# Tokens in two halves: attention steps placed between the matmuls of the FFN tiles, gate by tanh, no loops

## The edit

The tokens are taken in two halves of four tiles. Each FFN becomes two passes, one for a half: passes (layer, half) in the order (0,0), (0,1), (1,0), (1,1). A pass has as many tiles as the layer's FFN had, each with half of the matmuls (6 gate, 6 up, 6 down, of 512 columns), so that the weights of every tile are loaded and split twice, 146 times in all. One PSUM bank holds gate, one up, two the sum.

- Attention of layer 0 goes tile by tile (all 16 heads of a tile) in place of head by head. The first 64 steps and 8 more scores stand alone ahead of the FFN (the projection, norm and transposition of the first two tiles stand among them, those of the next two among four bridging steps). The other 56 scores and 60 attends are put into 36 tiles of pass (0,0), one or two in a tile (`paced`, in a rhythm of 2, 1, 2). The projection and norm of the second half follow in the last tiles of that pass.
- Attention of layer 1 for the first half is put into pass (0,1), that of the second half into pass (1,0), as 8 pairs of heads from tile 6 on, one pair to a tile. The parts are no longer stacked through DRAM: scores are 12 matmuls of 32 rows and 256 columns for a pair, in which the two heads alternate (`scores1`); the values' matmuls of a tile's four heads stand together (`attend1`). DVE no longer divides; POOL does.
- Silu(g) is computed as g*(1 + tanh(g/2))/2: ACT does Tanh (`th`), DVE one more operation per tile, `s_g = (th + 1) * g`; the 1/2 is in the routing weights. The router's sigmoid is done by tanh too. The built program has one ACT_TABLE_LOAD, where that of before has six.
- In pass (0,0) POOL takes the low part of `h`, in the other passes DVE.
- The hardware loops are gone.

Core of the diff (an "s" is a step of layer 0's attention, "j" a tile of a pass, "p" a pair of layer 1's attention):

```diff
-        h_hi = sb("h_hi", [P, 2, T], F32R)
+        h_hi = sb("h_hi", [P, 2, HT], F32R)
...
-                act.activation(s_g[:, cut], bank(4 + n), ACT.Silu).then_inc(c["silu"], 1)
...
+        PASSES = ((0, 0), (0, 1), (1, 0), (1, 1))
...
+        LEAD = A_STEPS + LAG
+        BRIDGE = 4
+        QUIET = SHARED_TILES[0]
...
+        def paced():
+            s, out, j = LEAD + BRIDGE, LEAD + BRIDGE - LAG, QUIET
+            while out < STEPS:
+                n = 1 if j % 3 == 1 else 2
+                SC[j] = list(range(s, min(s + n, STEPS)))
+                n = len(SC[j]) or 2
+                AT[j] = list(range(out, min(out + n, STEPS)))
+                s, out, j = s + len(SC[j]), out + len(AT[j]), j + 1
+            return j
...
+        X0 = (None, 6, 6, None)
+        XE = X0[1] + PAIRS1 + 1
+        AFTER_X = XE + 1
...
+                def scores1(half, p):
...
+                    for m in range(2):
+                        for i, (q, k) in enumerate(((q_hi, k1_hi), (q_hi, k1_lo), (q_lo, k1_hi))):
+                            for u in range(2):
+                                at = (p % 2 * 2 + u) * HD1
+                                rows = slice(at, at + HD1)
+                                last = pe.matmul(bank(4 + u)[:, m * D:(m + 1) * D], q[rows, m * P:(m + 1) * P], k[rows, t, :],
+                                                 start=i == 0, stop=i == 2)
+                    last.then_inc(cx["scores"], 1)
...
+                def attend1(half, i):
...
+                    for k in range(2):
+                        for j in range(PER_TILE):
+                            at = slice(j * HD1, (j + 1) * HD1)
+                            last = pe.matmul(bank(7)[at, 0:D], ctxT[:, k, t * P + j * HD1:t * P + (j + 1) * HD1],
+                                             a1pT[:, (PER_TILE * t + j) % (2 * PER_TILE), k, :], start=k == 0, stop=k == 1,
+                                             skip_group_check=True)
+                    last.then_inc(cx["out_ps"], 1)
...
+                for s in range(S_RING):
+                    scores(s)
+                for s in range(LEAD):
+                    if s + S_RING < LEAD:
+                        scores(s + S_RING)
+                    if s == 39:
+                        o_transposed(0, 0)
+                    elif s == 43:
+                        project(0, 0)
+                    elif s == 51:
+                        x_transposed(0, 0)
+                    if s >= LAG:
+                        t, head = step_at(s - LAG)
+                        if head == 0 and t >= 1:
+                            pe.wait_ge(c2["osb"], t)
+                        at = head * HD0
+                        attend(s - LAG, bank(0)[:, at:at + HD0])
...
+                for f in range(len(PASSES)):
+                    for j in range(TILES[PASSES[f][0]]):
+                        gate(f, j)
+                        after_gate(f, j)
+                        up(f, j)
+                        after_up(f, j)
+                        if FIRST[f] + j > 0:
+                            down(FIRST[f] + j - 1)
+                        after_down(f, j)
...
+                    act.activation(th, bank(2), ACT.Tanh, scale=0.5).then_inc(cf["th"], 1)
+                    if f == 0:
+                        for s in SC.get(j - 1, [])[1:]:
+                            exp(s)
+                    weights_hi(g + 2)
+                    if f == 0:
+                        for s in SC.get(j, [])[:1]:
+                            exp(s)
...
+                        if 0 <= p < PAIRS1:
+                            exp1(half, p)
...
+                    act.wait_ge(cf["h"], g + 1)
+                    act.activation(h_hi[:, g % 2, :], h_f, ACT.Copy).then_inc(cf["h_hi"], 1)
...
+                    dve.wait_ge(cf["th"], g + 1)
+                    if g > 0:
+                        dve.wait_ge(cf["h"], g)
+                    dve.scalar_tensor_tensor(s_g, th, 1.0, bank(2), ALU.add, ALU.mult).then_inc(cf["sg"], 1)
+                    if f == 0:
+                        for s in SC.get(j, [])[:1]:
+                            row_max(s)
+                    if 0 <= p < PAIRS1:
+                        row_max1(f - 1, p)
+                    dve.wait_ge(cf["u_ps"], g + 1)
+                    if not is_shared(g):
+                        dve.tensor_tensor(u_c, bank(3), comb_p[:, cols(f % 2)], ALU.mult).then_inc(cf["uc"], 1)
+                    if 0 <= p - 1 < PAIRS1:
+                        turned1(f - 1, p - 1)
+                    if f == 0 and AT.get(j, []):
+                        out_group(AT[j])
...
+                        dve.wait_ge(*up_read(g))
+                        dve.tensor_tensor(h_f, s_g, u_c, ALU.mult).then_inc(cf["h"], 1)
+                    if f == 0:
+                        for s in SC.get(j, [])[1:]:
+                            row_max(s)
+                    beside_h(f, j)
+                    if f > 0:
+                        dve.wait_ge(cf["h_hi"], g + 1)
+                        dve.tensor_tensor(h_lo[:, g % 2, :], h_f, h_hi[:, g % 2, :].bitcast(F32),
...
+                        for s in SC.get(j - 1, [])[1:]:
+                            quantize(s)
...
+                    weights_lo(g + 2)
+                    if f == 0:
+                        for s in SC.get(j, [])[:1]:
+                            quantize(s)
+                        pool.wait_ge(cf["h_hi"], g + 1)
+                        pool.tensor_tensor(h_lo[:, g % 2, :], h_f, h_hi[:, g % 2, :].bitcast(F32),
+                                           ALU.subtract).then_inc(cf["h_lo"], 1)
...
```

More of the change, by code:

```diff
@@ L41 @@
 S_RING = 3
+TH = NT // 2
+HT = T // 2
 QMAX, PMAX = 127.0, 255.0
@@ L46 @@
 HEADS1, HD1 = 8, 32
+SCALE1 = HD1 ** -0.5
+PER_TILE = P // HD1
+PAIRS1 = TH * PER_TILE // 2
+A1_RING = 2
 EXPERTS = 32
@@ L582, in build, with norm_at, norm1_at, post_bank @@
-        wt = {layer: [sem(f"w_ld{layer}_{i}") for i in range(RING)] for layer in range(2)}
-        TILES = {0: a["wffn0"].shape[0], 1: a["wffn1"].shape[0]}
+        def norm_at(r, u):
+            return (0, 2, 6, 10)[r] + u
+        def norm1_at(half, u):
+            return (4, 8)[half] + u
+        def post_bank(r, u, stage):
+            return 1 if r == 0 else {"o": 4 + u, "y": 6 + u, "x": 4 + u, "route": 6, "score": 7}[stage]
+        def tile_of(r, u):
+            return r % 2 * TH + 2 * u
@@ L657, in _, with row_max @@
-                for s in range(STEPS):
-                    head, qt = divmod(s, NT)
+                step = Chain(dve, cn["dve"])
+                def row_max(s):
                     dve.wait_ge(c2["scores"], s + 1)
@@ L699, in split_hi @@
-        def split_hi(act, ps, done, scale=None, norm=None):
-            for u in range(KD * NH):
-                n, k, cut = unit(u)
-                if norm is not None and k == 0:
-                    for pair in ((0, 1, 2), (3,))[n]:
-                        norm(pair)
-                act.wait_ge(ps, u + 1)
-                act.activation(actT_hi[:, k, cut], bank(4 + u % 2), ACT.Copy,
-                               scale=scale[:, k:k + 1] if scale is not None else 1.0).then_inc(done, 1)
@@ L1342, in _columns @@
+                for f in range(len(PASSES)):
+                    for j in range(TILES[PASSES[f][0]]):
+                        tile(f, j)
 def _columns(w):
```

1380 lines of the change are left out of this document (754 added, 626 removed).

## What the kernel has to compute

```python
x = x + tanh(g_xattn[0]) * L0_xattn(layernorm(x), ctx, Wq, bq, Wkv, bkv, Wp, bp)  # 16 heads of 16, all 1024 keys
x = x + tanh(g_ffn[0])   * L0_ffn(layernorm(x), ...)     # 32 experts of 176, top 8 of 4 groups, + shared 352
x = x + tanh(g_xattn[1]) * L1_xattn(layernorm(x), ctx, ctx)  # per sequence: 8 heads of 32, 256 keys
x = x + tanh(g_ffn[1])   * L1_ffn(layernorm(x), ...)     # 32 experts of 96, top 6, + shared 192
# ffn, for every expert e:  acc += combine[:, e] * ((silu(x @ Wg[e]) * (x @ Wu[e])) @ Wd[e])
```

## Where the time went without the edit

| | |
|---|---|
| median of 3 runs | 1046.97 us |
| the profiled execution's own time | 1046.06 us |
| its span, first to last instruction | 1044.2 us |
| mean granted clock of TensorE | 0.898 of full speed |
| PE busy | 902.4 us (86%) |
| DVE / ACT / POOL busy | 622.9 / 510.1 / 359.8 us |

### Profiler output for the unedited kernel

One profiled execution on the slowest core, in us unless ns is written; L12 is line 12 of the kernel. 1 busy time (PEld: TensorE's weight loads), 2 busy tenths in 40 slices (PEclk: granted clock), 3 DMA queues, 4 the chain that ended last, 5 costly groups with the idle time before them and its releaser, 6 DMA issues. The chain is left out here.

```text
span 1044.2 us, 16604 instructions
## 1 busy us (share of the span) xinstructions
PE 902.4 (86%) x5931; PEld 685.3 (66%) x5972; DVE 622.9 (60%) x991; ACT 510.1 (49%) x886; POOL 359.8 (34%) x344
## 2 busy tenths in 40 slices
PE   5537677777686999999999999994996899999998
PEld 5534444444465888888888888883554688888886
DVE  5988878887457444444455444545785444544554
ACT  4537878787563333334333333333776433333332
POOL 3515667767456122222222222205224512222220
PEclk9868866666688999999999999996998899999999
DMA  5008999999711111111111111013541111111001
GB/s 179 2 0 172 172 174 178 185 172 182 127 46 46 31 45 45 45 49 56 46 45 45 45 45 45 15 61 110 161 133 29 48 31 46 45 53 52 30 1 41
DMA packets 162679, 79.20 MB, mean 76 GB/s; under 512 B 138561, under 2 KB 152769, under 8 KB 162625
## 3 DMA queue, kind: packets, MB, share of 16 engines
q1 hardware_dynamic: 162352, 77.97, 34.2%
q10 hardware_dynamic: 272, 0.52, 0.1%
HBM read 39.67 MB, written 5.24 MB: 43 GB/s over the span
## 5 line engine op out<-in xcount | busy, mean ns | idle before, releaser
L830 POOL TENSOR_TENSOR wlo<-wraw,whi 128x768 fp32r<-128x768 f32 x73 | 134.8, 1848 | 435.2 <-ACT whi L871 435.2
L915 DVE TENSOR_TENSOR kstack<-psum,comb_p 128x512 f32<-128x512 f32 x136 | 94.1, 692 | 283.8 <-PE psum L222 283.8
L220 PE MATMUL psum<-actT_hi,whi 128*128 128x512 f32 x584 | 233.7, 400 | 2.2 <-ACT comb_p L876 2.2
L222 PE MATMUL psum<-actT_hi,wlo 128*128 128x512 f32 x584 | 232.6, 398 | 0.0
L221 PE MATMUL psum<-actT_lo,whi 128*128 128x512 f32 x584 | 232.4, 398 | 0.0
L882 ACT ACTIVATE kstack<-psum 128x512 f32<-128x512 f32 x146 | 87.4, 599 | 201.6 <-PE psum L222 201.5
L662 DVE TENSOR_REDUCE nmax<-psum 128x1 f32<-128x1024 f32 x128 | 154.1, 1221 | 31.5 <-ACT e L638 16.9
L677 POOL TENSOR_SCALAR xn<-e 128x1024 f16<-128x1024 f32 x128 | 134.1, 1047 | 84.7 <-ACT e L638 45.3
L638 ACT ACTIVATE e<-psum,nmax 128x1024 f32<-128x1024 f32 x128 | 142.6, 1114 | 40.0 <-POOL xn L677 31.4
L889 ACT ACTIVATE h_hi<-kstack 128x512 fp32r<-128x512 f32 x146 | 91.7, 628 | 128.2 <-DVE kstack L920 122.2
L220 PEld LDWEIGHTS psum<-actT_hi,whi 128*128 128x128 f32 x584 | 110.9, 190 | 29.3 <-ACT comb_p L876 2.9
(11 more groups left out here) (187 smaller groups left out, 1078.5 us busy)
## 6 DMA issues: line engine op xcount, KB each, us to landing
wraw<-in_wffn SPq DMA_DIRECT2D x73, 384.0 KB, 3.1
parts_dram<-h_hi SPq DMA_DIRECT2D x8, 512.0 KB, 3.3
actT_hi<-parts_dram SPq DMA_DIRECT2D x24, 128.0 KB, 3.0
actT_lo<-parts_dram SPq DMA_DIRECT2D x24, 128.0 KB, 3.0
pT<-xn SPq DMA_TRANSPOSE x128, 3.5
ctxT<-in_ctxT SPq DMA_DIRECT2D x2, 512.0 KB, 4.9
x<-in_x SPq DMA_DIRECT2D x1, 1024.0 KB, 8.2
ctok<-in_ctx SPq DMA_DIRECT2D x1, 1024.0 KB, 10.8
```

The costliest lines, as they stand in the source:

```text
L220: pe.matmul(out, l_hi, r_hi, start=start, stop=False, **kw)
L222: return pe.matmul(out, l_lo, r_hi, start=False, stop=stop, **kw)
L830: pool.tensor_tensor(wlo[:, i, :], wraw[:, i, :], whi[:, i, :].bitcast(F32), ALU.subtract).then_inc(c["w_lo"], 1)
L915: dve.tensor_tensor(u_c[:, cut], bank(6 + n), comb_p[:, cut], ALU.mult).then_inc(c["uc"], 1)
```

## Timing with the edit

The edit saved 6.4% of the run time.

The changed kernel takes 980.44 us (median of 4 runs, 977.45 to 981.83), the kernel before 1047.2: a ratio of 0.9356, 95% interval 0.9331 to 0.9381. The prediction was 1002 us in a range of 955 to 1055; the time lies at the very edge of the likeliest case's own 980 to 1022. The profiled execution took 977.45 us, its span is 975.7 us, 23.7 less than the 999.4 of the sum.

A forecast was written before the change was run, and what follows sets the result against it. PE bounds the FFN stages, with room where it idles in layer 0's attention and the bridges. Terms 184.6 + 18 + 610.3 + 84.5 + 20 + 58 + 17 + 7 sum to 999.4, forecast 1002 us, range 955 to 1055.

The forecast's parts named there:

- the likeliest case: Whole kernel: the forecast case, 980 to 1022 us around a sum of 1002, given chance 0.48.
- a second bound: Paced tiles of pass (0,0): POOL needs 16.9 us for three tiles with waits, close behind PE's 18.2.
- The loop through the split: Tiles without attention: h_f waiting on POOL's split closes a loop of 4.4 us against PE's 4.18.
- Attention between the matmuls: Pass (0,0): 56 scores and 60 attends add 65.5 us, 57 plus 8.5 for second scores waiting on their bank.
- Pairs: Layer 1's attention in its FFN-paced tiles: 58 us, 47 for 16 tiles' scores, transposes and switching, the rest for values.
- PE at its floor: Rival, whole kernel: split slips into a gap, bridge and routing stop halve, score strips run side by side; 958 us, chance 0.20.
- Port and rest: Port loop 20 us (0.22 in 92 tiles without attention), plus 17 for norm, routing and sums in passes 2 to 4.
- Second half's projection to routing: First pass: projection, transposition and routing of the second half of the tokens on PE, 7 us.
- Bridge and ends: Bridge from the 64th attend to the first gate 18 us, bounds 11 and 22.3; tail at the kernel's end 7 us.
- POOL and DVE do block each other: Rival, tiles without attention: h_f and low part both meet a POOL instruction, 5.3 us a tile, 1085 us; chance 0.12.
- The clock did not fall: Rival, paced tiles: short attends lower the granted clock to 0.69, 68 us more, 1070 us; chance 0.07.
- Strips did not serialise: Rival, attention among matmuls: values one after the other (+22), 0.25 more a step for switching (+15), 1039 us; chance 0.13.

The follow-up runs named there:

- experiment 1: Changed kernel with the weights' high part taken ahead of tanh on ACT in passes 2 to 4, so POOL's split starts earlier: 981.57 us, ratio 0.9372.
- experiment 2: Changed kernel with up times routing weight written to a PSUM bank instead of SBUF in the last pass only: 975.9 us, ratio 0.931.
- experiment 6: Changed kernel with the gate by Silu on ACT in place of tanh and DVE's added operation: 1037.26 us, ratio 0.9922.
- experiment 5: Changed kernel with layer 1's scores of both heads in the same 32 rows and all four heads' values in the same 32 columns: 1008.23 us, ratio 0.9641.
- experiment 7: Changed kernel with the 60 attends within the first pass cut to 2 matmuls from 16: 980.36 us, ratio 0.9365.
- experiment 12: On top of experiment 11, one input of each stretched routing operation moved to a free PSUM bank: 965.81 us, ratio 0.923.
- experiment 11: Changed kernel with u_c in PSUM behind the routing of passes 2 to 4, plus the first pass's routing weights transposed later: 974.77 us, ratio 0.9317.
- experiment 3: Changed kernel with one head's six score matmuls of layer 1 together instead of alternating between two heads: 978.66 us.
- experiment 4: Changed kernel with one head's two value matmuls of layer 1 together instead of four heads in turn: 980.89 us.

## Afterwards

### Why the prediction was right, and where its sum was off

| term | predicted | measured | from |
|---|---|---|---|
| preparation | 82.9 | 82.9 | stages |
| lead, to the 64th attend | 101.7 | 102.7 | stages |
| bridge | 18 | 19.9 | stages |
| matmuls of the FFN | 610.3 | 610.3 | 146 x 4.18, taken as predicted; pure tiles reach 4.19 in experiments 1 and 2 |
| routing in the first pass | 12 | 11.0 | 208.03 to 231.60, less 3 x 4.18 |
| 56 scores, 60 attends | 65.5 | 55.4 | 205.91 - 36 x 4.18 |
| second half's projection to routing | 7 | 11.2 | 44.66 - 8 x 4.18 |
| pairs of layer 1 | 58 | 46.5 | 69.23 + 69.26 - 22 x 4.18 |
| loop at the port, and what else remains | 37 | 26.3 | the other rows, less 76 x 4.18 |
| ends | 7 | 9.4 | 2.5 + 11.04 - 4.18 |

Against the earlier trace rows the span is 68.5 us shorter. The attention of layer 0 went from 198.5 us to 102.7 + 55.4 (40.4 less), that of layer 1 from 70.6 to 46.5 (24.1 less). Everything else, the preparation and the FFN's matmuls aside, went from 81.9 to 77.8 us: what the bridges gave, the port, the routing and the norms took back. Two conditions carry the gain: with Silu's table loads 57 us of it would be gone (experiment 6), and with one strip 27.8, more than all of layer 1's share (experiment 5).

*What held.* The paced tiles are PE's at a clock of 1.00, 17.2 us for three against 18.2. They are PE's only just: a second bound stands at 16.9 (experiment 7), as written, though by another chain than POOL's sum, so that the two numbers are the same is chance. The loop through the split sets the pure tile: 4.36 against 4.4, shown from two sides (experiments 1 and 2) and by Silu, which took work from DVE and changed nothing. The lead and the first gate (205.51 against 203) are in place, tables are loaded once. That the total still falls within 980 to 1022 is by 0.44 us and luck: three terms were too dear by 10 to 12 us each, four too cheap by 9.5 together.

*Attention between the matmuls, 10.1 too dear.* The step that failed is the 8.5 us for a second score that waits for its bank. It did not come: PE is busy in 205.09 of the 205.91 us, and 55.4 us are 56 x 0.42 + 60 x 0.46 = 51.1 and 4.3 for everything else.

*Pairs, 11.5 too dear.* I laid column strips side by side but row strips one after the other, 1.44 us for 12 matmuls, "that no row here has 32-row matmuls" being the reason. They took 0.70, and in one strip 0.24 for two. So the tiles with a pair took 6.1 to 7.2 us, half of them less than the 6.5 to 9 expected. This is the part of the rival "PE at its floor" that came true; the Trainium skill (TensorE: Matmul & The Clock Gate, Part 3, Packing small matmuls) has it, and the trace agrees, with a factor of two for two strips.

*Port and rest, 10.7 too dear: too many tiles.* 0.22 x 92 had the loop in every tile without attention. Only 46 run at 4.36, which makes 46 x 0.18 = 8.3 us of the 20; those with norm or routing are longer for that, which I had priced beside it once more, at 17, and which comes to the other 18.

*Second half's projection to routing, 4.2 too cheap.* I had summed PE's matmuls alone. The lock on the small operations of the routing is in it: 2.6 of the 4.2 us go when they read from PSUM (experiment 12). The routing in the first pass has 2.7 us of the same in its 11.0. Bridge and ends, 1.9 and 2.4 too cheap, were not followed up.

*The rivals.* POOL and DVE do block each other, but as a rule once a tile: the low part of h takes 0.77 us in the mean, where it took 0.69 before, not a second wait. The clock did not fall. Strips did not serialise. The prediction had for this rival that every operation of the old routing chain that met POOL waited; that is too wide: MATCH_REPLACE8 (L728), with which the experts are picked, took 0.17 to 0.18 us during the split of 328.72 to 330.71 and as long behind it. The price that no rival had is the coupling: the lock makes the time depend on where the routing falls against the split, 5 to 6 us at one place, which hid the gain in experiments 1, 7 and 11.

### What to carry to other kernels

When a stage of attention idles PE, putting its steps between another stage's matmuls can cost little more than their own PE time. Here it was 55.4 us for 51.1, with the clock at 1.00 and one table of ACT for both; price the table loads in the chain, not in ACT's sum. Before trusting an overlap, list the DVE operations with two SBUF inputs that can start beside a POOL instruction, and give them one input in PSUM. Here that cost one more operation of 0.3 us for each routing of layer 0, and the operations so changed took their own time beside a split too; one stop of PE of 3.63 us remained. A gain in one place that does not show in the total may have been paid back at the next unlucky meeting; compare stage by stage before calling it nothing.

### Not expected of the hardware

- PE takes matmuls of another strip out of program order: three places ahead in experiment 3, with the same 0.70 us, and six in experiment 4. The same Part 3 of the Trainium skill has matmuls in strict order of issue; this trace differs, with a pair of records starting together where the program has three of one head first, and the measurement decides.
- A small operation of DVE can cost six times its length beside POOL: 1.86 us for 0.29 (experiment 1). With one input in PSUM it takes 0.29 beside the split (experiment 12).
- A stop of PE costs twice: behind the 4.88 us at the first routing matmuls came 0.43 us apart, the lower level of 1.2 GHz, and the stage around it has a mean clock of 0.79; the paced tiles behind it have 1.00.
